# An LSTM scan beside a mixture of experts: two columns per gate output in PSUM instead of three, four filler products per step

## What was changed

The part of x is now multiplied by the weights' scale and written into the same PSUM column in which TensorE accumulates the large terms, so each output has two columns and the scans are 8 wide instead of 12. The tanh takes the scale back by a value in a register. Before each step's products VectorE writes both columns of each gate (zero and x's part) by copies: one for g and i, one for f, one for o, the last two with a semaphore that TensorE waits for. In `low` the order of the gates is g, i, f instead of f, g, i. `low` moves 24 columns instead of 32, `high` 28 for g and o and 4 for f and i. At the end of each step's TensorE part `fill` multiplies four times 128 columns into a PSUM range that nobody reads. The lower part of h is now computed before c is halved and before o is seeded, and after f is seeded. The sum of o lies in PSUM instead of SBUF. The split of x's next tile into two parts moves from GpSimd to ScalarE (step 60) and VectorE (steps 61 and 63).

```diff
@@ -22,9 +22,11 @@
 G, I, F, O = range(4)
-PARTS = 3
-WIDE = 32
+PARTS = 2
+LOW_COPIES, HIGH_COPIES = 12, 7
 APART = 16
+FILL = 4
+BESIDE = 384
 LO = 2.0 ** 12
@@ -94,19 +96,17 @@
         parts = [gates[:, q * BANK:q * BANK + HC * PARTS] for q in range(4)]
-        gif_xw = gates.rearrange("p (q n) -> p q n", n=BANK)[:, G:O, 0:HC * PARTS].rearrange(
-            "p q (c j) -> p q c j", j=PARTS)[:, :, :, PARTS - 1]
-        o_xw = parts[O].rearrange("p (c j) -> p c j", j=PARTS)[:, :, PARTS - 1]
-        def beside(q, n, at=256):
+        gi_seed = gates.rearrange("p (q n) -> p q n", n=BANK)[:, G:F, 0:HC * PARTS]
+        def beside(q, n, at=BESIDE):
...
         g_sum, i_sum, f_sum = (beside(q, HC * PARTS) for q in (G, I, F))
-        fac = beside(I, HC * 3, 288).rearrange("p (c j) -> p c j", j=3)
-        tf = beside(F, HC, 288)
+        fac = beside(I, HC * 3, BESIDE + 32).rearrange("p (c j) -> p c j", j=3)
+        tf, o_sum = beside(F, HC, BESIDE + 32), beside(F, HC * PARTS, BESIDE + 64)
         cs = beside(O, HC * 3).rearrange("p (c j) -> p c j", j=3)
-        tc = beside(O, HC, 288)
+        tc = beside(O, HC, BESIDE + 32)
@@ -146,21 +145,20 @@
-        sc = sb("sc", [P, 6])
-        unit, one_unit, half_lo, s_wh_lo, wh_g, wh_g_lo = (sc[:, j:j + 1] for j in range(6))
+        sc = sb("sc", [P, 7])
+        unit, two_unit, to_tanh, half_lo, s_wh_lo, wh_g, wh_g_lo = (sc[:, j:j + 1] for j in range(7))
         xw_scale = sb("xw_scale", [P, 2])
...
         hw0 = sb("hw0", [P, GATES])
-        hh = sb("hh", [P, KC, B, 2], F16)
-        h_lo, h_hi = hh[:, :, :, 0], hh[:, :, :, 1]
+        hh = sb("hh", [P, KC, 2, B], F16)
+        h_lo, h_hi = hh[:, :, 0, :], hh[:, :, 1, :]
         h32 = sb("h32", [P, 2, HS, HC])
-        seeds = sb("seeds", [P, 2, HS, GATES])
+        seeds = sb("seeds", [P, 2, HS, GATES, PARTS])
         part_fac = sb("part_fac", [P, HC, PARTS])
-        o_sum = sb("o_sum", [P, HC * PARTS])
         addend = sb("addend", [P, HC, 3])
@@ -255,18 +253,10 @@
-                g.tensor_copy(seeds[:, q % 2, :, :].rearrange("p s g -> p (s g)"), xw[:, first]).then_inc(s_staged, 1)
+                g.tensor_tensor(seeds[:, q % 2, :, :, 1].rearrange("p s g -> p (s g)"), xw[:, first],
+                                unit.broadcast_to([P, HS * GATES]), ALU.mult).then_inc(s_staged, 1)
...
-            def split(at):
-                g.tensor_tensor(x_scaled[:], x_sb[:, :, at], s_xin.rearrange("p (k t) -> p k t", k=1).broadcast_to([P, KC, TT]),
-                                ALU.mult).then_inc(s_parts, 1)
-                pool.wait_ge(s_parts, 1)
-                g.tensor_copy(x_part[0][:], x_scaled[:]).then_inc(s_parts, 1)
-                take_back(pool, s_parts, 2)
-                g.tensor_tensor(x_part[1][:], x_scaled[:], x_part[0][:], ALU.subtract).then_inc(s_xpart, 1)
@@ -320,6 +304,10 @@
+            act.wait_ge(s_scale, 5)
+            by_unit = nc.scalar.alloc_register("by_unit")
+            nc.scalar.reg_load(by_unit, to_tanh[0:1, :].bitcast(U32))
@@ -327,17 +315,17 @@
                 act.wait_ge(s_sum, 5 * s + F_OF)
-                activation(tf, last_of(f_sum), ACT.Tanh, scale=0.5).then_inc(s_tanh, 1)
+                activation(tf, last_of(f_sum), ACT.Tanh, scale=by_unit).then_inc(s_tanh, 1)
...
                 activation(addend[:, :, 0:2], last_of(g_sum).rearrange("p (c o) -> p c o", o=1).broadcast_to([P, HC, 2]),
-                           ACT.Tanh, scale=0.5).then_inc(s_scan, 1)
+                           ACT.Tanh, scale=by_unit).then_inc(s_scan, 1)
                 act.wait_ge(s_sum, 5 * s + I_OF)
-                activation(fac[:, :, 1], last_of(i_sum), ACT.Tanh, scale=0.5).then_inc(s_scan, 1)
+                activation(fac[:, :, 1], last_of(i_sum), ACT.Tanh, scale=by_unit).then_inc(s_scan, 1)
                 act.wait_ge(s_sum, 5 * s + O_OF)
-                activation(to[:], last_of(o_sum[:]), ACT.Tanh, scale=0.5).then_inc(s_tanh, 1)
+                activation(to[:], last_of(o_sum), ACT.Tanh, scale=by_unit).then_inc(s_tanh, 1)
@@ -374,9 +362,15 @@
+            def split_hi(tile):
+                activation(x_part[0][:], x_sb[:, :, (tile + 2) * TT:(tile + 3) * TT], ACT.Identity, scale=s_xin).then_inc(s_parts, 1)
...
                 first_tile(s)
+                if s == SPLIT_HI:
+                    split_hi(0)
             take_back(act, s_sum, 5 * TS)
@@ -420,11 +412,10 @@
-            link(v.memset(part_fac[:], 1.0))
+            link(v.memset(wx_part[1][:, 0, 0:BESIDE], 0.0))
+            link(v.memset(seeds[:], 0.0))
             link(v.memset(part_fac[:, :, 0], 0.0))
             link(v.memset(part_fac[:, :, 1], 1.0 / LO))
-            link(v.memset(fac, 1.0))
-            link(v.memset(fac[:, :, 0], 0.0))
             link(v.memset(c_now[:], 0.0))
@@ -432,6 +423,8 @@
             dve.wait_ge(s_xwp0, 1)
+            link(v.memset(fac, 1.0))
+            link(v.memset(fac[:, :, 0], 0.0))
             link(v.tensor_copy(hw0[:], acc_lg[:, 0:GATES]))
@@ -444,8 +437,8 @@
             dve.wait_ge(s_scale, 4)
-            link(v.reciprocal(one_unit, unit))
-            link(v.tensor_copy(part_fac[:, :, 2], one_unit.broadcast_to([P, HC])))
+            link(v.tensor_scalar(two_unit, unit, 2.0, None, ALU.mult))
+            v.reciprocal(to_tanh, two_unit).then_inc(s_scale, 1)
             dve.wait_ge(s_xw0, 48)
@@ -469,9 +462,10 @@
             dve.wait_ge(s_xwc0, MC + 1)
-            v.tensor_copy(gif_xw, of_gif(xw[:, 0:O * HC]))
-            v.tensor_copy(o_xw, xw[:, O * HC:GATES]).then_inc(s_hhi, 1)
+            for q in range(4):
+                ins = v.tensor_scalar(parts[q].rearrange("p (c j) -> p c j", j=PARTS)[:, :, 1], xw[:, q * HC:(q + 1) * HC], unit, None,
+                                      ALU.mult)
+            ins.then_inc(s_hhi, 1)
             v.memset(hw0[:], 0.0).then_inc(s_hlo, 1)
@@ -590,7 +584,7 @@
                 dve.wait_ge(s_mul, 4 * s + O_OF)
-                summed(o_sum[:], O).then_inc(s_sum, 1)
+                summed(o_sum, O).then_inc(s_sum, 1)
@@ -600,7 +594,7 @@
-                v.tensor_copy(gif_xw, of_gif(seeds[:, piece % 2, at, 0:O * HC]))
+                v.tensor_copy(gi_seed, seeds[:, piece % 2, at, 0:F * HC, :].rearrange("p (q c) j -> p q (c j)", c=HC))
                 dve.wait_ge(s_tanh, 3 * s + TO_OF)
@@ -611,13 +605,16 @@
+                v.tensor_copy(parts[F], seeds[:, piece % 2, at, F * HC:O * HC, :].rearrange("p c j -> p (c j)")).then_inc(s_seeded, 1)
+                dve.wait_ge(s_own, 2 * s + 2)
+                v.scalar_tensor_tensor(h_lo, h_hi, -LO, by_batch(h_now), ALU.mult, ALU.add).then_inc(s_hlo, 1)
...
-                v.tensor_copy(o_xw, seeds[:, piece % 2, at, O * HC:GATES])
-                dve.wait_ge(s_own, 2 * s + 2)
-                v.scalar_tensor_tensor(h_lo, h_hi, -LO, by_batch(h_now), ALU.mult, ALU.add).then_inc(s_hlo, 1)
+                v.tensor_copy(parts[O], seeds[:, piece % 2, at, O * HC:GATES, :].rearrange("p c j -> p (c j)")).then_inc(s_seeded, 1)
@@ -652,15 +649,27 @@
+            def split_lo(k, tile):
+                dve.wait_ge(s_parts, tile + 1)
+                ins = v.scalar_tensor_tensor(x_part[1][:, k, :], x_sb[:, k, (tile + 2) * TT:(tile + 3) * TT], s_xin,
+                                             x_part[0][:, k, :], ALU.mult, ALU.subtract)
+                if k == KC - 1:
+                    ins.then_inc(s_xpart, 1)
...
                 first_tile(s)
+                if s in SPLIT_LO:
+                    split_lo(SPLIT_LO.index(s), 0)
             round_end()
...
                     mixture(s, ch)
+                    if s in SPLIT_LO and it < NT - 1:
+                        split_lo(SPLIT_LO.index(s), it)
                 round_end()
@@ -675,26 +684,29 @@
-            def again(at, n):
-                return at.rearrange("p b (r j) -> p r b j", r=1).broadcast_to([P, n, B, at.shape[2]])
...
-                n = WIDE // B
+                n = LOW_COPIES
                 for m in range(KC):
                     for c in range(KC):
-                        mm(copies(q, m, n)[:, :, :, 0:1], wh_lo[:, c, (q * KC + m) * P:(q * KC + m + 1) * P],
-                           again(hh[:, c, :, 1:2], n), start=(m == 0 and c == 0), stop=False, skip_group_check=True)
-            def high(q):
-                n = WIDE // B // 2
+                        mm(copies(q, m, n)[:, :, :, 0], wh_lo[:, c, (q * KC + m) * P:(q * KC + m + 1) * P],
+                           hh[:, c, 1:2, :].broadcast_to([P, n, B]), start=False, stop=False, skip_group_check=True)
+            def high(q, n):
...
                     for c in range(KC):
-                        last = mm(copies(q, m, n)[:, :, :, 0:2], wh_hi[:, c, (q * KC + m) * P:(q * KC + m + 1) * P],
-                                  again(hh[:, c, :, :], n), start=False, stop=True, skip_group_check=True)
+                        last = mm(copies(q, m, n)[:, :, :, 0:2],
+                                  wh_hi[:, c, (q * KC + m) * P:(q * KC + m + 1) * P],
```

(51 more changed lines are left out.)

## What the kernel has to compute

```python
xW = jnp.einsum('ntd,dk->tnk', x, Wx) + b
def step(carry, xw_t):
    prev_h, prev_c = carry
    a = xw_t + prev_h @ Wh
    i = jax.nn.sigmoid(a[:, :Hdim])
    f = jax.nn.sigmoid(a[:, Hdim:2 * Hdim])
    o = jax.nn.sigmoid(a[:, 2 * Hdim:3 * Hdim])
    g = jnp.tanh(a[:, 3 * Hdim:])
    next_c = f * prev_c + i * g
    next_h = o * jnp.tanh(next_c)
    return ((next_h, next_c), next_h)
...
x = x + hs
s = jax.nn.sigmoid((concat([x, t_emb]) @ W_router.T))
sel_scores = s + router_bias
_, topk_idx = jax.lax.top_k(sel_scores, TOP_K)
...
shared_out = mean over e of (silu(x @ s_w1[e].T) * (x @ s_w3[e].T)) @ s_w2[e].T
routed_out = sum over e of (gelu(x @ r_w1[e].T) @ r_w2[e].T) * gates_full[:, e]
x = x + (shared_out + routed_out) / (N_SHARED + TOP_K)
```

## Where the time went without the edit

| what | value |
|---|---|
| time, median of 3 runs | 2022.76 us (2022.18 to 2022.83) |
| the profiled execution's own time | 2023.38 us |
| its span | 2021.6 us |
| PE busy | 1655.5 us (82%), 37,356 matmuls |
| VectorE (DVE) busy | 1619.1 us (80%) |
| ScalarE (ACT) busy | 806.0 us (40%) |
| GpSimd (POOL) busy | 135.1 us (7%) |
| granted TensorE clock, mean | 0.997 of full speed |
| idle of PE before `low`, until the upper part of h is there | 346.1 us in 1,019 waits |
| idle of ACT before the first tanh of a step, until the forget gate's sum is there | 1051.5 us in 1,024 waits |

### Profiler output for the unedited kernel

How to read it: one execution, slowest core, us unless ns; L and a number is a source line. 1 busy time by engine, 2 the same in 40 slices (tenths; PEclk the granted TensorE clock), 3 DMA queues, 4 the chain that set the end, 5 groups by cost and what they waited for, 6 DMA issues and landing times. The chain is left out here.

```text
span 2021.6 us, 95636 instructions
## 1 busy us (share of the span) xinstructions
PE 1655.5 (82%) x37356; PEld 1456.2 (72%) x37356; DVE 1619.1 (80%) x14263; ACT 806.0 (40%) x5529; POOL 135.1 (7%) x457
## 2 busy tenths in 40 slices
PE   7888888788888888888888887888888888888888
PEld 6777777777777777777777776777777777777777
DVE  6888788787878878788787877878788787887874
ACT  3554343343433434343343433434334343433432
POOL 0000000000000000000000000000000000000000
PEclk9999999999999999999999999999999999999999
DMA  5000000000000000000000000000000000000000
GB/s 232 3 3 3 3 6 3 6 3 3 6 3 6 3 3 6 3 6 3 6 3 3 6 3 6 3 3 6 3 5 3 4 4 3 6 3 6 3 3 7
DMA packets 7223, 19.85 MB, mean 10 GB/s; under 512 B 1136, under 2 KB 5616, under 8 KB 5872
## 3 DMA queue, kind: packets, MB, share of 16 engines
q1 hardware_dynamic: 6768, 13.73, 1.8%
HBM read 11.63 MB, written 2.10 MB: 7 GB/s over the span
## 5 line engine op out<-in xcount | busy, mean ns | idle before, releaser
L687 PE MATMUL gates<-hh,wh_lo 128*128 128x32 f16 x16384 | 820.7, 194 | 349.1 <-DVE hh L608 346.1
L687 PEld LDWEIGHTS gates<-hh,wh_lo 128*128 128x128 f16 x16384 | 597.9, 98 | 544.5 <-DVE hh L608 541.2
L695 PE MATMUL gates<-hh,wh_hi 128*128 128x32 f16 x16384 | 696.7, 183 | 4.2 <-DVE hh L620 4.2
L578 DVE TENSOR_TENSOR_SCAN gates<-part_fac,gates 128x12 f32<-128x12 f32 x3072 | 395.6, 186 | 262.3 <-PE gates L695 238.7
L330 ACT ACTIVATE gates<-gates 128x4 f32<-128x4 f32 x1024 | 161.8, 158 | 1051.5 <-DVE gates L578 1051.5
L695 PEld LDWEIGHTS gates<-hh,wh_hi 128*128 128x128 f16 x16384 | 572.9, 96 | 6.1 <-DVE hh L620 6.1
L340 ACT ACTIVATE to<-o_sum 128x4 f32<-128x4 f32 x1024 | 212.3, 207 | 116.0 <-DVE o_sum L578 0.8
L605 DVE TENSOR_SCALAR to<-to 128x4 f32<-128x4 f32 x1024 | 175.0, 171 | 71.3
L597 DVE TENSOR_TENSOR_SCAN gates<-gates,addend 128x12 f32<-128x12 f32 x1024 | 194.9, 190 | 0.0
L591 DVE SCALAR_TENSOR_TENSOR addend<-gates,c_now 128x4 f32<-128x4 f32 x1024 | 167.7, 164 | 25.1
L333 ACT ACTIVATE addend<-gates 128x8 f32<-128x8 f32 x1024 | 182.2, 178 | 0.0
(11 more groups left out here) (131 smaller groups left out, 1571.3 us busy)
## 6 DMA issues: line engine op xcount, KB each, us to landing
rw_sb<-rw SPq DMA_DIRECT2D x2, 2048.0 KB, 22.2
sw_sb<-sw SPq DMA_DIRECT2D x3, 1024.0 KB, 13.3
outT<-osb SPq DMA_DIRECT2D x16, 128.0 KB, 2.2
x_sb<-xT SPq DMA_DIRECT2D x1, 1920.0 KB, 9.7
wh_sb<-wh SPq DMA_DIRECT2D x1, 1024.0 KB, 4.7
wx_sb<-wx SPq DMA_DIRECT2D x1, 1024.0 KB, 6.5
x_sb<-xT SPq DMA_DIRECT2D x1, 128.0 KB, 4.8
eye_sb<-eye SPq DMA_DIRECT2D x1, 64.0 KB, 6.0
```

Of the source, the lines that this page charges most:

```text
L578: return v.tensor_tensor_scan(dst, part_fac[:].rearrange("p c j -> p (c j)"), parts[q], 0.0, ALU.mult, ALU.add)
L687: mm(copies(q, m, n)[:, :, :, 0:1], wh_lo[:, c, (q * KC + m) * P:(q * KC + m + 1) * P], again(hh[:, c, :, 1:2], n), start=(m == 0 and c == ...
L695: last = mm(copies(q, m, n)[:, :, :, 0:2], wh_hi[:, c, (q * KC + m) * P:(q * KC + m + 1) * P], again(hh[:, c, :, :], n), start=False, stop ...
```

## A guess before measuring

Bound by the chain through a step, about 1.90 us, 1,024 times. 669 x 0.055 = 37 us gained less 355 x 0.03 = 11 lost, net 26, somewhat more if low gains further: 1990 us, range 1935 to 2018.

## Timing with the edit

Change in run time: -3.0%.

The changed kernel takes 1960.86 us (median of 4 runs, 1959.25 to 1962.17) against 2022.47 us for the kernel before: a ratio of 0.9695, 95% interval 0.9678 to 0.9712. It is 61.6 us faster.

A forecast was written before the change was run, and what follows sets the result against it.

The forecast's parts named there:

- The gain of a free step: Chain through a step without other work in the way: low, f's last product and the scans together save about 0.055 us.
- the other 355: Steps where VectorE did not wait for TensorE: a busy VectorE is close to the path, 0.03 us lost each, 11 in all.
- Low's products: Low's twelve products per step: 24 columns bring them from 28 ns to 26 at best, about 0.025 us gained.
- the pace hardly follows the columns: Low at 28 ns and high at about 26 both move 32 columns, so fewer columns should gain low little.
- The last product of f: End of f's products in high: four columns instead of 28 more shorten only this product, by 0.01 us.
- The scans: Sums of f and o on VectorE: 8 elements instead of 12 save about 10 ns in each.
- The fillers: TensorE before low: PE idles for 0.52 us, and four loads and products take 0.22, so they fit.
- VectorE takes part of it back: VectorE after h: one more copy per step, mixture's slice some 0.1 us later, 0.41 us product ending after f's products are ready.
- The strongest way to the other side: Semaphore waits and filler delay low and high 0.04 us per step, slices cost 0.08 in the busy third: about 2035 us.

## Review

### Why the prediction was right, and where its gain was too small

Forecast were 1990 us, a gain of about 33 us, within 1935 to 2018; measured were 1960.9 us, a gain of 61.6 us. The direction and the mechanism held: the kernel is bound by the chain through a step, and the change shortens that chain in low, in high and in the sum of f. The size did not. The sum of the terms was a net gain of 26 us, and the forecast's 33 added some microseconds for which it named no term. The gain of a free step, in which no other work stands in the way, was forecast as 0.055 us and was 0.078. It was counted for 669 steps only, with a loss for the other 355, and nearly all steps have it. Two costs and one gain outside the step were not seen.

**The main cause.** Fewer moved columns per product, together with the lower part of h computed one instruction earlier, let high start sooner in every step: 0.506 instead of 0.551 us behind the upper part of h. The median step went from 1.903 to 1.825 us, 79.8 us over 1,023 steps. 0.050 us of it are the moved columns: the kernel before with only these numbers changed had a step of 1.853 us and took 1981.7 us, and the changed kernel with low's products alone back at 32 columns had 1.875 us and took 1998.9 us. The rest needs the earlier lower part of h: with it computed last, and all else as changed, the step was 1.879 us and the time 2009.3 us. The two are not additive. High needs both low's products issued and the lower part of h. In the kernel before, low's products let it start at 0.551 us behind the upper part of h, while the lower part would have allowed about 0.526 (it starts at 0.320, and high can follow 0.206 behind it), so the order alone had nothing to give (with the lower part early and low's products back at 32 columns high started at 0.548). With fewer columns low's products allow 0.506, and the lower part has to be earlier for it. So either of the two undone takes 0.050 or 0.054 of the 0.078 us away.

**Low's products** (forecast: 28 ns each fall to 26, 0.025 us). They fell to 25 ns, 0.042 us from low to high, and high's first two weight loads, which had been spaced like low's, gave another 0.008. The step of the reasoning that failed is that the pace hardly follows the columns. I had read it from two groups of products with 32 columns, low at 28 to 29 ns and high at about 26; they differ in their patterns (low writes single columns in PSUM, high two side by side), and so said nothing of columns. For low the columns matter between 24 and 32; high stayed at 25 ns with 4, 28 and 32. The Trainium skill, TensorE: Matmul & The Clock Gate, section "Wait — 56ns, not 53.3ns?", says that two products never start less than about 25 ns apart and gives 25 ns for 32 columns. The traces agree for the floor and for high's 32 columns; low's 32 columns take 28 to 29, and there the measurement decides.

**The last product of f** (forecast: 0.010 us for 4 columns in place of 32). The size was right: with 32 columns in every product of high, and all else as changed, the sum of f came 0.012 us later. But most of this did not reach the time, which rose only from 1960.9 to 1964.2 us, as the fewer columns cost clock. From high to the sum of f the step gained 0.026 us in all; 0.006 of it no run isolates.

**The scans** (forecast: 0.010 us in the sum of f and as much in that of o). The sum of f gave 0.006 us, and o nothing: from tanh of f to the next h it is 0.806 us before and 0.805 after.

**The fillers** (forecast: they fit into TensorE's idle time and cost nothing). So it was: without them the kernel took 1962.9 us with the same median step.

**VectorE takes part of it back** (forecast: in the third of the steps in which VectorE had not waited for TensorE ahead of a sum, the gain is lost and 0.03 us more, 11 us in all). This was the largest error of the sum. Those 355 steps did not lose 11 us but gained 20.2, a mean of 0.057 and a median of 0.076 us; the others, forecast at 37 us, gained 51.0. That VectorE had not waited did not mean that it was on the path. The slice does start 0.1 us later, as forecast (0.49 us after the upper part of h instead of 0.39). But the step with the 0.41 us product of the routed experts, on which I had built the argument, stays at 1.826 us: the product starts 0.49 us after h and the sum of f 0.82 us after h, before the product's record has ended, because these instructions overlap (h here is its upper part). I had put their durations end to end. What VectorE does take is 6.2 us where it was 0.3, in some of the router's steps, in which a chain of its operations ends late, up to 0.11 us each.

**Not foreseen.** First, the scaled seeds put a GpSimd multiplication in front of the second step, and it begins so late that the chain starts 7.9 us later; with one small multiplication moved ahead of it the kernel took 1954.6 us. Second, with fewer columns the granted clock falls to 1.2 GHz at tile boundaries, where the mixture has hardly any products: 9.0 us more at the tiles' first four steps than before (10.1 against 1.1), and an excess of only 0.7 us with 32 columns in high and none with 32 in low. Third, the move of x's split away from GpSimd removed a stall of 7.1 us that I had not looked for; this is read from the traces of before and after, and no run isolates it. The three together cost about 10 us (7.9 + 9.0 - 7.1).

Summed, in us: -79.8 for the median step, +7.9 for the start, +9.0 for the clock, +5.9 for the router's steps, -7.1 for x's split on GpSimd, and +0.9 at a tile's last two steps, where x is split and the output written now. That is -63.2 of the 63.4 us between the two profiled spans; the rest lies in the first tile and the end.

The strongest way to the other side (waits in TensorE's queue and fillers delaying low and high by 0.04 us per step) did not occur: low starts 0.212 us after the upper part of h, where it was 0.215.

### What to carry to other kernels

When a step is a cycle of small instructions, write down for every place where two inputs join how much earlier the second one arrives: shortening the later one counts only up to that. Here the fewer columns were worth 42 us in the old order, and with them in place the order alone decides over 48. To learn what columns cost, vary their number in the same product; two products that have the same number and differ in pattern do not tell. Do not take a step without a recorded wait for one in which the engine is on the path: compare the lengths of the steps. Before giving an engine a new kind of operation at the start of a chain, look in the trace for how long its first one took to begin.

### What the runs showed of the hardware

- A float16 product of 128 x 128 weights that writes single PSUM columns starts 28 to 29 ns after the one ahead with 32 moved columns and 25 ns after it with 24; one that writes pairs starts after 25 ns with 4, 28 or 32. What in the pattern makes the difference was not tried. High's first two weight loads behind a slow low are spaced like low's. The Trainium skill's floor of 25 ns, cited above, holds in all.
- High's first load follows the start of the lower part of h by 0.21 us where that is the last thing missing (the instruction of 0.15 us included).
- GpSimd's first multiplication of the run started 11.9 us after the reduction over partitions ahead of it had ended, and its next one 0.17 us after the first. In the kernel before, where two copies stood between, GpSimd idled 7.6 us ahead of its first multiplication; a copy showed no such delay. The Trainium skill, GPSIMD Engine Reference, section "2.1 Instruction dispatch", gives about 6 us for the first call of freshly loaded code; the 11.9 us are about twice that, and whether such loading is what GpSimd does in this time the trace does not show.
- Granted clock at a tile's boundary: 0.59 of full speed over 4.2 us after PE had been busy for 2.55 of 3.60 us, and 1.00 after 2.59 of 3.70 us with 32 columns in every product of high. PE's busy share is nearly the same, so it does not foretell the clock here; the number of moved columns is what differed.
- VectorE's instructions overlap: a sum of f started 0.33 us behind the start of an operation of 0.41 us.
